# Powers summed on VectorE from PSUM, final addition on GpSimd, attention matmuls one chunk earlier

**Profiler page.** The page is one execution under the profiler, slowest core; times in us unless marked ns, Lnnn a source line. Parts: engine busy times, 40 slices in busy tenths (PEclk is TensorE's granted clock), DMA queues, the critical chain, the costliest instruction groups (busy, mean ns, idle before and its releaser), DMA issues.

```text
span 823.4 us, 14417 instructions
## 1 busy us (share of the span) xinstructions
PE 760.9 (92%) x4732; PEld 642.1 (78%) x4732; DVE 638.1 (78%) x1493; ACT 369.8 (45%) x686; POOL 420.6 (51%) x414
## 2 busy tenths in 40 slices
PE   2957789999999999999999999999998999999997
PEld 2746668887878878878887888878887888888876
DVE  2266778788889788898788788888887798888852
ACT  3455435435554445444554445445553444444311
POOL 0122474654557554754577554755567455555510
PEclk9875889999999999999999999999999999999999
DMA  7758688877878988876978879877978878886621
GB/s 197 232 185 247 209 254 256 268 200 228 273 241 254 265 252 242 269 243 196 294 243 274 231 227 279 249 250 212 282 244 269 214 251 270 263 272 209 204 81 52
DMA packets 65662, 193.08 MB, mean 234 GB/s; under 512 B 13548, under 2 KB 23180, under 8 KB 62612
## 3 DMA queue, kind: packets, MB, share of 16 engines
q0 software_dynamic: 23040, 83.90, 34.3%
q1 hardware_dynamic: 31988, 72.93, 30.8%
q10 hardware_dynamic: 10560, 35.33, 11.1%
HBM read 117.41 MB, written 50.33 MB: 204 GB/s over the span
## 4 chain that ended last, share of the span: by engine, by line
PE 45%; DVE 25%; DMA 14%; issue 6%; ACT 5%; POOL 3%; SPq 1%; ACTq 0%; POOLq 0%; DVEq 0%
PE o_ps L537 23%; DMA rolled<-y_d,off 12%; DVE row L1115 7%; DVE eo_lo L1056 4%; PE h_ps L677 4%; PE x_ps L666 2%; PE t_ps L611 2%; PE x_ps L562 2%; PE t_ps L634 2%; PE x_ps L544 2%; DVE row L1227 2%; PE c_ps L537 2%; DVE idx L1076 1%; PE t_ps L621 1%; DVE x_lo L1056 1%
## 5 line engine op out<-in xcount | busy, mean ns | idle before, releaser
L1317 POOL DMA_INDIRECT rolled<-y_d,off x160 | 195.5, 1222 | 272.1 <-DVE mirror L1083 125.7
L1115 DVE SCALAR_TENSOR_TENSOR row<-rolled,weight,row 128x1024 f32<-128x1024 f32 x160 | 222.9, 1393 | 38.0 <-DMA rolled<-y_d,off 34.2
L537 PE MATMUL o_ps<-wt_hi,x_hi 128*128 128x512 f32 x512 | 217.7, 425 | 0.6 <-ACT o_ps L933 0.6
L537 PE MATMUL o_ps<-wt_lo,x_hi 128*128 128x512 f32 x512 | 203.1, 397 | 0.0
L537 PE MATMUL o_ps<-wt_hi,x_lo 128*128 128x512 f32 x512 | 203.0, 396 | 0.0
L537 PEld LDWEIGHTS o_ps<-wt_hi,x_hi 128*128 128x128 f32 x512 | 96.7, 189 | 25.4 <-issue 5.7
L537 PEld LDWEIGHTS o_ps<-wt_hi,x_lo 128*128 128x128 f32 x512 | 96.5, 188 | 23.2
L537 PEld LDWEIGHTS o_ps<-wt_lo,x_hi 128*128 128x128 f32 x512 | 97.1, 190 | 15.7
L1337 POOL TENSOR_TENSOR eo<-turn 1x128 f32<-1x128 f32 x32 | 26.2, 820 | 84.4 <-ACT turn L904 84.4
L666 PEld LDWEIGHTS x_ps<-mix,row 128*128 128x128 f32 x512 | 62.8, 194 | 2.8
L677 PE MATMUL h_ps<-aw,turn 128*128 128x136 f32 x512 | 64.6, 279 | 0.0
(11 more groups left out here) (170 smaller groups left out, 1387.4 us busy)
## 6 DMA issues: line engine op xcount, KB each, us to landing
y_d<-y ACTq DMA_DIRECT2D x64, 512.0 KB
row<-in_x SPq DMA_DIRECT2D x32, 512.0 KB, 7.4
out<-row SPq DMA_DIRECT2D x32, 512.0 KB, 4.4
adapter<-g_hi SPq DMA_DIRECT2D x62, 256.0 KB, 5.0
adapter<-g_lo SPq DMA_DIRECT2D x31, 256.0 KB, 6.1
r<-in_L_cond_A SPq DMA_DIRECT2D x60, 64.0 KB
r<-in_L_cond_B SPq DMA_DIRECT2D x56, 64.0 KB
rolled<-y_d,off POOLq DMA_INDIRECT x160, 6.7
```

The source lines that it names most:

```text
L537: last = pe.matmul(dst, a, b, start=start and n == 0, stop=stop and n == len(todo) - 1, skip_group_check=seeded_dst)
L1115: dve.scalar_tensor_tensor(rows[:, :], from_buffer[:, :], weight[:, n:n + 1], rows[:, :], ALU.mult, ALU.add).then_inc(sum_step, 1)
L1317: pool.indirect_dma_start(out=rolled[at % RB][:, :], out_offset=None, in_=y2_d[u], in_offset=bass.IndirectOffsetOnAxis(ap=off[s % 2][:, n: ...
```

**Old kernel.**

| what | value |
|---|---|
| median of three runs | 817.42 us |
| profiled execution: own time, span | 825.18 us, 823.4 us |
| PE busy | 760.9 us (92%) |
| DVE busy | 638.1 us (78%) |
| ACT busy | 369.8 us (45%) |
| POOL busy | 420.6 us (51%) |
| mean DMA rate | 234 GB/s |
| ACT copy of 128x1024 out of PSUM (L911, mean of 32) | 1.038 us |
| DVE even sums `uv` of 128x128 (L1175, L1176, mean) | 0.287, 0.284 us |
| one base chunk in the chain (six matmuls L537) | 1.40 us |
| PE busy, 200 to 300 us of the span | 97.09 us of 100 |

**Computes.**

```python
# attention on y, the low-rank adapter's output
Bx = einsum('bni,bri->bnr', x, B[ids]);  y = einsum('bnr,bor->bno', Bx, A[ids])
f = rfft(y);  corr = irfft(f * conj(f))          # autocorrelation along L
weights, delay = top_k(corr, 6);  w = softmax(weights)
x = x + sum_k w_k * y[(l + delay_k) % L]         # rolled copies of y
# channel mix, then base matmul and the two best of eight low-rank experts
z = einsum('bct,bcd->bdt', x, W_mix[cond])
x = x + z @ W_base.T + b_base + 2 * lora_experts(z)
```

**Change tried.** VectorE takes over `powers` from GpSimd. ScalarE squares in two halves: one to SBUF (`sin2`), one into the PSUM tile `c_ps` (`cos2`), so that one operand of each sum is in PSUM. GpSimd takes `uv` (`even_sums`) and the final addition (`out_added`), for which ScalarE first copies `o_ps` to SBUF (`out_copied`). On TensorE `b_times_x`, `bx_repeated`, `spectrum` and `adapter_out` are each one chunk earlier, and VectorE's and ScalarE's orders follow.

```diff
+        ffn = sb("ffn", [P, L])
-        sq = turn[:, :].rearrange("p (b g r) -> p b g r", b=2, g=4)
-        pw = turn[:, 0:4 * P].rearrange("p (a h r) -> p a h r", a=2, h=2)
+        sin2 = turn[:, 0:4 * P].rearrange("p (a h r) -> p a h r", a=2, h=2)
+        cos2 = c_ps[:, :].rearrange("p (a h r) -> p a h r", a=2, h=2)
# TensorE, adapter_out
-                pe.wait_ge(sq_out, s + 1)
+                pe.wait_ge(sq_out, 2 * s + 2)
# TensorE, slot
+                    if c == 0 and attn:
+                        b_times_x(s, u, i)
                     if c == 1 and attn:
-                        b_times_x(s, u, i)
+                        bx_repeated(s)
                     if c == 2 and attn:
-                        bx_repeated(s)
-                    if c == 2 and u == 0 and prep:
+                        spectrum(s, u, i)
+                    if c == 3 and u == 0 and prep:
...
-                    if c == 3 and attn:
-                        spectrum(s, u, i)
...
-                    if c == 4 and attn:
+                    if c == 3 and attn:
                         adapter_out(s, u)
# ScalarE
             def square(s):
                 act.wait_ge(spec_mm, s + 1)
-                act.activation(turn[:, :], t_ps[:, :], ACT.Square).then_inc(sq_out, 1)
+                act.activation(turn[:, 0:4 * P], t_ps[:, 4 * P:], ACT.Square).then_inc(sq_out, 1)
+                if s > 0:
+                    act.wait_ge(top_step, TOPS * (s - 1) + 2)
+                else:
+                    act.wait_ge(st_out, 2)
+                act.activation(c_ps[:, :], t_ps[:, 0:4 * P], ACT.Square).then_inc(sq_out, 1)
             def bias_seeded(t):
-                act.wait_ge(out_add, t)
+                act.wait_ge(out_read, t)
                 act.activation(o_ps[:, :], bias[:, :], ACT.Copy).then_inc(seeded, 1)
+            def out_copied(t):
+                act.wait_ge(out_mm, t + 1)
+                if t > 0:
+                    act.wait_ge(out_add, t)
+                act.activation(ffn[:, :], o_ps[:, :], ACT.Copy).then_inc(out_read, 1)
# ScalarE, slot: y_store ahead of ht_hi; then
                 if attn:
                     eo_high(s)
+                if has(t):
+                    out_copied(t)
                 if has(m):
                     mixed_out(m)
# VectorE
+            def powers(s):
...
+                dve.wait_ge(sq_out, 2 * s + 1)
+                if s > 0:
+                    dve.wait_ge(eo_h, s)
+                step(dve.tensor_tensor(eo[0:1, 2, :], sin2[0:1, 0, 0, :], sin2[0:1, 0, 1, :], ALU.add))
+                step(dve.memset(sin2[0:1, 0, :, :], 0.0))
+                dve.wait_ge(sq_out, 2 * s + 2)
+                step(dve.tensor_tensor(cos2[:, :, 0, :], cos2[:, :, 0, :], sin2[:, :, 0, :], ALU.add), False)
+                step(dve.tensor_tensor(sin2[:, :, 1, :], cos2[:, :, 1, :], sin2[:, :, 1, :], ALU.add))
+                if s > 0:
+                    dve.wait_ge(uv_out, 2 * s)
+                step(dve.tensor_tensor(ev[:, :, :], cos2[:, :, 0, :], sin2[:, :, 1, :], ALU.add), False)
+                step(dve.tensor_tensor(eo[:, 0:2, :], cos2[:, :, 0, :], sin2[:, :, 1, :], ALU.subtract), False)
             def eo_low(s):
-                dve.wait_ge(fold_step, FS * s + FS)
-                dve.tensor_tensor(uv[:, 0, :], ev[:, 0, :], ev[:, 1, :], ALU.add).then_inc(uv_out, 1)
-                dve.tensor_tensor(uv[:, 1, :], ev[:, 0, :], ev[:, 1, :], ALU.subtract).then_inc(uv_out, 1)
# VectorE, slot
+                if attn:
+                    bx_masked(s)
                 if has(m):
                     add_rolled(m, 3)
                 if attn:
-                    bx_masked(s)
+                    stack_low(s)
                 if has(m):
                     add_rolled(m, 4)
-                if attn:
-                    stack_low(s)
                 if has(t):
                     router(t, 1)
+                if attn:
+                    powers(s)
...
+                if attn:
+                    eo_low(s)
                 if has(last):
                     add_rolled(last, 2)
-                if attn:
-                    eo_low(s)
-                if has(t):
...
-                    dve.tensor_tensor(rows[:, :], o_ps[:, :], rows[:, :], ALU.add).then_inc(out_add, 1)
# GpSimd
+            def out_added(t):
...
+                pool.tensor_tensor(rows[:, :], ffn[:, :], rows[:, :], ALU.add).then_inc(out_add, 1)
-            def powers(s):
...
+            def even_sums(s):
+                pool.wait_ge(fold_step, FS * s + 5)
                 if s > 0:
+                    pool.wait_ge(corr_mm, s)
+                pool.tensor_tensor(uv[:, 0, :], ev[:, 0, :], ev[:, 1, :], ALU.add).then_inc(uv_out, 1)
+                pool.tensor_tensor(uv[:, 1, :], ev[:, 0, :], ev[:, 1, :], ALU.subtract).then_inc(uv_out, 1)
             def slot(s, u, i):
+                if has(t - 1):
+                    out_added(t - 1)
                 if has(last):
                     gather(last, (u - 1) % U, range(3))
                 if has_attn(s):
-                    powers(s)
+                    even_sums(s)
```

More of the change, by code:

```diff
@@ L311, in tiles @@
         out_add = sem("out_add")
+        out_read = sem("out_read")
         cleared = sem("cleared")
@@ L317, in tiles @@
         blk = ctx.enter_context(nc.Block())
-        TOPS, RS, FS = 15, 9, 5
+        TOPS, RS, FS = 15, 9, 6
         SUMS = NSEL + 1
@@ L591, in adapter_out0 @@
             def adapter_out0():
-                pe.wait_ge(sq_out, 1)
+                pe.wait_ge(sq_out, 2)
                 for h in range(2):
@@ L920, in eo_high @@
             def eo_high(s):
-                act.wait_ge(fold_step, FS * s + FS)
+                act.wait_ge(fold_step, FS * s + 5)
                 if s > 0:
@@ L925, in eo_high @@
                 copy(eo[MROWS - 1:MROWS, 2, :], ev[0:1, 1, :]).then_inc(mid_row, 1)
+                act.wait_ge(fold_step, FS * s + FS)
                 act.wait_ge(mid_row, s + 1)
@@ L967, in slot @@
                     b_out(g)
+                if attn:
+                    y_store(s, u)
                 if has(t):
@@ L973, in slot @@
                 if attn:
-                    y_store(s, u)
-                if attn:
                     eo_high(s)
+                if has(t):
+                    out_copied(t)
                 if has(m):
@@ L1171, in w_low, with step @@
                         wt_hi[:, 4 * h:4 * h + 4, m * P:(m + 1) * P]).then_inc(w_l, 1)
+            def powers(s):
+                n = [FS * s]
+                def step(ins, wait=True):
+                    ins.then_inc(fold_step, 1)
+                    n[0] = n[0] + 1
+                    if wait:
+                        dve.wait_ge(fold_step, n[0])
+                dve.wait_ge(sq_out, 2 * s + 1)
[10 more added lines that the diff above has]
+                step(dve.tensor_tensor(eo[:, 0:2, :], cos2[:, :, 0, :], sin2[:, :, 1, :], ALU.subtract), False)
             def eo_low(s):
-                dve.wait_ge(fold_step, FS * s + FS)
-                dve.tensor_tensor(uv[:, 0, :], ev[:, 0, :], ev[:, 1, :], ALU.add).then_inc(uv_out, 1)
-                dve.tensor_tensor(uv[:, 1, :], ev[:, 0, :], ev[:, 1, :], ALU.subtract).then_inc(uv_out, 1)
                 dve.wait_ge(eo_h, s + 1)
@@ L1245, in _ @@
             w_low(1)
+            dve.wait_ge(cleared, 1)
+            powers(0)
             w_low(2)
@@ L1255, in _ @@
             top_delays(0, 0)
+            w_low(3)
+            powers(1)
             weights(0)
             add_y(0)
-            w_low(3)
             add_rolled(0, 0)
@@ L1271, in _ @@
             w_low(5)
+            powers(2)
             add_rolled(0, 3)
@@ L1301, in bias_added @@
                 pool.tensor_tensor(rows[:, :], rows[:, :], bias[:, :], ALU.add).then_inc(biased, 1)
+            def out_added(t):
+                rows = row[t % NROW]
+                pool.wait_ge(out_read, t + 1)
+                if t == 0:
+                    pool.wait_ge(biased, 1)
+                pool.tensor_tensor(rows[:, :], ffn[:, :], rows[:, :], ALU.add).then_inc(out_add, 1)
             def gather(s, u, ns):
@@ L1319, in gather @@
                                             ).then_inc(rolled_in[at % RB], 16)
-            def powers(s):
[L1323 to L1331, removed]
-                if s > 0:
[L1333 to L1342, removed]
+            def even_sums(s):
+                pool.wait_ge(fold_step, FS * s + 5)
+                if s > 0:
+                    pool.wait_ge(corr_mm, s)
+                pool.tensor_tensor(uv[:, 0, :], ev[:, 0, :], ev[:, 1, :], ALU.add).then_inc(uv_out, 1)
+                pool.tensor_tensor(uv[:, 1, :], ev[:, 0, :], ev[:, 1, :], ALU.subtract).then_inc(uv_out, 1)
             def slot(s, u, i):
                 t, last, g = s - LAG, s - 1, i + 1
+                if has(t - 1):
+                    out_added(t - 1)
                 if has(last):
@@ L1360, in slot @@
                     a_low(g)
```

(8 more changed lines are left out.)

**Outcome.** Run time went up by 6.5%.

The changed kernel took 871.58 us (median of four runs, 867.79 to 876.80) against 818.23 us before (four runs): a ratio of 1.0649, 95% interval 1.056 to 1.0737. It is 53 us slower; 15 us faster had been forecast.

What follows compares the result with a forecast made beforehand. TensorE was taken to set the pace, standing still mainly for VectorE, 23.2 us in sum. Some 17 us back, less 2.2 us of tail, made 15 us: predicted 802 us, range 790 to 817.

Steps and rivals of the forecast that it cites:

- 2.2 us of tail: At the kernel's end, a copy of 1.04 us and a GpSimd addition of 2.40 us replace 1.23 us: 2.2 us more.
- 1.23 us off VectorE's load per slot: VectorE gives up the final addition, 1.23 us, as part of the balance of its load per slot.
- VectorE would lose 0.3 us per slot: VectorE gains powers of some 2.3 us, sheds other work and eo_lo delay; its load per slot falls by about 0.3 us.
- 0.86 us of each eo_lo should vanish: VectorE's correction eo_lo, 1.29 us on average but 0.43 us in the chain, should lose about 0.86 us each.
- the late corrections come from GpSimd's powers: After the square, eo_lo on VectorE starts 7.5 us after ScalarE finished; GpSimd's powers were said to fill most of that.
- The stated way to slower: Powers ahead of ht_lo in VectorE's queue hold expert matmuls about 1 us more in 32 slots: 836 us; slower 0.10.
- the prices of the powers: On VectorE, four 128x256 operations at about 0.43 us and two of one partition at no more than 0.3 us: some 2.3 us.
- Both squares did end within one weight chunk: A condition set against the gain: both squares must end within one weight chunk of 1.40 us.
- The forecast saving: Some 17 us of TensorE's 23.2 us of waits for VectorE come back, less 2.2 us for the tail: 15 us.

**Why the prediction was wrong.**

The main cause of the loss: the final addition, moved to GpSimd as an instruction that works wholly in SBUF, blocks VectorE. It takes 2.37 us in each of 32 slots, often straight behind GpSimd's folds or its `g_lo` subtraction, and VectorE's instructions with all operands in SBUF stand still meanwhile. They did so beside 19 of the 32 additions; beside 12 others VectorE had an instruction with an operand in PSUM, and that one was not held. One rolled addition of 1.28 us lasted 6.27 us over two such GpSimd instructions. Four groups of VectorE instructions (eo_lo, the small part of eo_hi, the rolled additions, the delay) took 38.2 us more in sum: 318.3 us after, of which 43.8, 20.8, 237.2 and 16.5, against 280.1 us before, of which 41.1, 10.7, 222.9 and 5.4. With GpSimd's addition cut to 2 of 1024 columns and all else as changed, the time fell from 871.6 to 825.7 us: 45.9 us. TensorE's wait for VectorE ahead of the correlation matmuls, 12.2 us before and 21.9 us after, was then 7.3 us, and TensorE's busy time, 760.9 and 777.9 us, was 760.3 us.

The second cause: VectorE adds the previous y to the row behind the powers, and ScalarE may only then copy the new y into that buffer; the high part of the expert input follows on ScalarE. With that addition alone moved ahead of the router's second half and the powers, the time was 849.4 us, 22.2 us less. With both edits it was 807.1 us, 64.5 us less than the changed kernel.

Point by point:

- **The failed step: the final addition on GpSimd was priced only as 2.2 us of tail, and as 1.23 us off VectorE's load per slot.** The tail was right: the GpSimd addition took 2.37 us and the copy 1.02 us, in place of 1.23 us. That VectorE would lose 0.3 us per slot was wrong: its busy time rose from 638.1 to 693.7 us. The prediction had seen the interference in eo_lo, 1286 ns on average where it took 0.43 us alone, and put it on the powers or folds of GpSimd; it did not ask whether the addition that came in their place would do the same. So "0.86 us of each eo_lo should vanish" failed too: the mean was 1368 ns. With the final addition back on VectorE, out of PSUM, the time was 839.3 us although VectorE had 1.23 us more to do per slot.
- **Misread: "the late corrections come from GpSimd's powers".** In the trace before, the 12 eo_lo of more than 0.43 us stood beside GpSimd's folds (six), its `g_lo` (five) and its bias addition (one), which all stayed on GpSimd; none stood beside the powers. Of the 12.2 us for which TensorE waited ahead of the correlation matmuls, 10.6 us lie right behind the eleven beside folds and `g_lo`. The powers stretched some rolled additions instead, to 1.55 us and more. Whether eo_lo would have met the folds with the powers gone and nothing else changed was not tested.
- **Left out: the handover of y.** The prediction placed the powers ahead of the expert input's low part in VectorE's queue, but not ahead of the addition of y that ScalarE waits for. Before, ScalarE's copy of y waited for TensorE's matmul, 31.1 us in sum; after, it waited 98.5 us in sum until VectorE's addition ended, about 73 us of it behind the end of the matmul.
- **The stated way to slower, the powers holding the expert matmuls about 1 us per slot (836 us), was right in place and not in path.** TensorE's wait for that low part rose from 7.4 to 21.5 us. But VectorE was seldom late through its own queue: in 24 of the 32 slots it sat idle, 25.6 us in sum, waiting for ScalarE's high part; in seven a rolled addition held it for more than 1 us. The sum does not hold either: 1 us in each of 32 slots and 2.2 us of tail, on the 817.4 us of before with the other waits kept, make 851.6 us. 836 us comes out only on top of the forecast 802 us, in which part of those waits is already won.
- **Right: the prices of the powers.** The wide sums with an operand in PSUM took 0.41 to 0.43 us and the two of one partition 0.27 us. Both squares did end within one weight chunk: TensorE's next matmuls waited for them once, 2.4 us, in the start.
- **The forecast saving exists in part.** With both causes taken away the kernel took 807.1 us, 1.7% below the one before (ratio 0.9833), near the 802 us forecast; but that run also spares GpSimd nearly the whole addition. With the whole addition made by VectorE and y added first, the time was 820.6 us, the same as before (ratio 1.0011). No kernel that computes the whole output came out faster than before.
- **What ScalarE's copy of the dense output costs by itself was not measured.** It stayed in the kernel of 807.1 us, so it is no large part of the loss.

**What to carry to other kernels.**

Before work goes from VectorE to GpSimd, list the operands: an addition with everything in SBUF can cost VectorE its duration again wherever VectorE's own SBUF instructions come up (here 2.43 us for an operation of 0.16 us), and GpSimd instructions queued back to back can add up to one block. An interference read from a mean belongs to the instructions that lie beside the long cases in the timeline; look there before one engine's work is blamed. When an operation is put into an engine's fixed order, look at each buffer that the operations behind it release, and at who waits for it on the other engines, not only at the engine's own sum. A wait that a profile names "issue" on an engine that follows a semaphore can be such a buffer.

**What the runs showed of the hardware.**

In the six slots in which GpSimd's `g_lo` and its addition followed each other without a gap, VectorE's rolled addition did not slip in between them: it stood through both, 6.27 to 6.29 us for one of 1.28 us. Where 0.14 us lay between two GpSimd instructions (122.82 to 122.96 us), VectorE's eo_lo came through. The Trainium skill ("SBUF — State Buffer", section "Summary: rules for kernel authors") has the blocked instruction stand until the other has finished; here it stood through two in a row. GpSimd's addition itself hardly varied (2.33 to 2.39 us over 32), and neither did VectorE's instructions with one operand in PSUM: `x_lo`, the low part of the mixed rows, took 673 to 693 ns in all 64.

A long stall of TensorE also cost clock. After the changed kernel's correlation had waited for eo_hi, the sixteen matmuls that follow took 3.57 us where they took 2.02 us in the slot before. Busy us of the engines (PE, PEld, DVE, ACT, POOL), then the granted clock, the DMA share and GB/s, around that stall:

```profile
440.00:445.00 5.00, 4.04 (x19) 2.93 (x18) 3.04 (x4) 2.95 (x6) 2.38 (x2) 1.00 0.83 327
445.00:450.50 5.50, 3.56 (x27) 3.16 (x25) 5.18 (x3) 4.12 (x7) 5.18 (x5) 1.00 0.51 192
450.50:455.00 4.50, 4.50 (x24) 4.50 (x25) 4.36 (x12) 0.00 (x0) 0.00 (x0) 0.62 0.45 153
455.00:460.00 5.00, 5.00 (x41) 3.92 (x40) 3.49 (x17) 2.09 (x7) 1.24 (x2) 1.00 0.93 208
```

TensorE was busy 4.04 of 5 and 3.56 of 5.5 us; then the granted clock over 4.5 us was 0.62 of full speed, mostly the lower of its levels, 1.2 GHz, and then full again. Over the kernel the busy time of TensorE rose by 17.0 us with the same 4,732 matmuls (760.9 to 777.9 us). How much of that is clock was not separated.
